# GpSimd adds the output parts and closes a pair's output later; VectorE's second step in another order

## What was changed

In step 1, for every slot:

- The two additions of the stored parts leave VectorE's `finish`. ScalarE scales the second part by `ratio` (ahead of its copies for the projection), GpSimd adds both parts (`sum_parts`), and VectorE waits for `y_sum`.
- GpSimd's gamma, beta and residual (`scale_and_add`) no longer follow `normalize` directly. They wait for `listing[0]`, which VectorE raises ahead of the first tile's eight searches in the next slot; `sum_parts` waits for `listing[1]`, ahead of the second tile's.
- VectorE takes both row maxima of the next pair between the two searches, makes the first guess for the next pair ahead of `window` and not inside it, and does the next pair's early probe between the two passes of `keep` and not behind them.
- SyncE stores the output of pair g-2 and reloads `xres` behind the loads of the parts. GpSimd's slots are written out and not looped.

```diff
--- before.py
+++ after.py
@@ -135,7 +135,6 @@
         yvar = sb("yvar", [P, TILES, 2])
         ystd = sb("ystd", [P, TILES])
         yrstd = sb("yrstd", [P, TILES])
-        cols = sb("cols", [P, 3, TILES])
         spare = w[:, 6 * CHUNK:]
         var = spare[:, 0:2 * NT].rearrange("p (t k) -> p t k", k=2)
         rstd = spare[:, 2 * NT:3 * NT]
@@ -229,6 +228,12 @@
         part_ready = sem("part_ready")
         part_stored = [sem(f"part_stored{a}") for a in range(TILES)]
         part_loaded = [sem(f"part_loaded{a}") for a in range(TILES)]
+        xres_loaded = [sem(f"xres_loaded{a}") for a in range(TILES)]
+        part_scaled = sem("part_scaled")
+        y_sum = sem("y_sum")
+        pool_scaled = sem("pool_scaled")
+        pool_summed = sem("pool_summed")
+        listing = [sem(f"listing{a}") for a in range(TILES)]
         aim_set = sem("aim_set")
         probed = sem("probed")
         y_var = sem("y_var")
@@ -381,8 +386,6 @@
                             load_queries(a, 1, 0)
                         load_slab(0, 0, 1, 0)
                         load_slab(0, 1, 1, 0)
-                    if step and end and (not isinstance(g, int) or g >= 2):
-                        store_out(g - 2)
                     if end:
                         for a in range(TILES):
                             t = TILES * (g - 1) + a
@@ -395,8 +398,11 @@
 
                                 wait(sp, y_ready, TILES * (g - 1) + a - TILES + 1)
                                 sp.dma_start(part[a][:, :], part_dram[bass.ds(t, 1)].rearrange("t p d -> p (t d)")).then_inc(part_loaded[a], 16)
-                                wait(sp, y_done, TILES * (g - 1) + a - TILES + 1)
-                                sp.dma_start(xres[a], x3[bass.ds(t, 1)].rearrange("t p d -> p (t d)")).then_inc(part_loaded[a], 16)
+                    if step and end:
+                        if not isinstance(g, int) or g >= 2:
+                            store_out(g - 2)
+                        for a in range(TILES):
+                            sp.dma_start(xres[a], x3[bass.ds(TILES * (g - 1) + a, 1)].rearrange("t p d -> p (t d)")).then_inc(xres_loaded[a], 16)
                     if begin:
                         for a in range(TILES):
                             for p in range(PARTS):
@@ -796,6 +802,10 @@
                         base = entries_before(step, g - 1) + TILES * PASSES
                         banks = BANKS_OUT[step]
                         if step:
+                            for a in range(TILES):
+                                act.wait_ge(part_loaded[a], 16 * g)
+                                act.activation(part[a][:, D:2 * D], part[a][:, D:2 * D], ACT.Copy,
+                                               scale=ratio[:, bass.ds(TILES * (g - 1) + a, 1)]).then_inc(part_scaled, 1)
                             for a in range(TILES):
                                 for k in range(banks):
                                     n = a * banks + k
@@ -889,22 +899,40 @@
                         for a in range(TILES):
                             t = per_tile(0, g + 1, a)
                             for i in range(2):
-                                part = slice(i * NT // 2, (i + 1) * NT // 2)
+                                half = slice(i * NT // 2, (i + 1) * NT // 2)
                                 wait(pool, cols_added[i], 16 * t)
-                                pool.dma_start(colacc[:, part, :], adjt[bass.ds(t, 1), :, part, :].rearrange("t p b n -> p (t b) n"),
+                                pool.dma_start(colacc[:, half, :], adjt[bass.ds(t, 1), :, half, :].rearrange("t p b n -> p (t b) n"),
                                                accum_op=ALU.add).then_inc(cols_added[i], 16)
-                    if end and step == 1:
-                        for a in range(TILES):
-                            n = 2 * (TILES * (g - 1) + a) + 1
-                            pool.wait_ge(y_ready, TILES * (g - 1) + a + 1)
-                            pool.wait_ge(part_loaded[a], 32 * g)
-                            pool.tensor_tensor(y[a], y[a], gb[:, 0, :], ALU.mult).then_inc(pool_chain, 1)
-                            pool.wait_ge(pool_chain, n + 1)
-                            pool.tensor_tensor(y[a], y[a], gb[:, 1, :], ALU.add).then_inc(pool_chain, 1)
-                            pool.wait_ge(pool_chain, n + 2)
+                    def scale_and_add(pair):
+                        for a in range(TILES):
+                            pool.wait_ge(y_ready, TILES * pair + a + 1)
+                            pool.wait_ge(xres_loaded[a], 16 * (pair + 1))
+                            pool.tensor_tensor(y[a], y[a], gb[:, 0, :], ALU.mult).then_inc(pool_scaled, 1)
+                            pool.wait_ge(pool_scaled, 2 * (TILES * pair + a) + 1)
+                            pool.tensor_tensor(y[a], y[a], gb[:, 1, :], ALU.add).then_inc(pool_scaled, 1)
+                            pool.wait_ge(pool_scaled, 2 * (TILES * pair + a) + 2)
                             pool.tensor_tensor(y[a], y[a], xres[a], ALU.add).then_inc(y_done, 1)
 
-                slots(slot, pool, step)
+                    def sum_parts(pair):
+                        for a in range(TILES):
+                            pool.wait_ge(op_copied, per_tile(1, pair, a) + 1)
+                            pool.wait_ge(part_scaled, TILES * pair + a + 1)
+                            pool.tensor_tensor(y[a], y[a], part[a][:, 0:D], ALU.add).then_inc(pool_summed, 1)
+                            pool.wait_ge(pool_summed, TILES * pair + a + 1)
+                            pool.tensor_tensor(y[a], y[a], part[a][:, D:2 * D], ALU.add).then_inc(y_sum, 1)
+
+                    if step == 1 and end:
+                        if g >= 2:
+                            if solve:
+                                pool.wait_ge(listing[0], g + 1)
+                            scale_and_add(g - 2)
+                        if solve:
+                            pool.wait_ge(listing[1], g + 1)
+                        sum_parts(g - 1)
+                        if not solve:
+                            scale_and_add(g - 1)
+
+                slots_in_line(slot, step)
 
 
         @block.vector
@@ -1175,11 +1203,14 @@
                         dve.drain()
                         return dve.value_load(flagm[0:1, 0:1], min_val=0, max_val=1)
 
-                    def collect(a):
+                    def collect(a, first=False):
 
                         dve.scalar_tensor_tensor(w[:, 0:N], es[a][:, 0:N], T["u"][:, a:a + 1], es[a][:, 0:N],
                                                  ALU.is_lt, ALU.mult, accum_out=T["W"][:, a:a + 1])
-                        dve.drain()
+                        if first and step:
+                            dve.drain().then_inc(listing[a], 1)
+                        else:
+                            dve.drain()
                         for i in range(SEGMENTS):
                             dve.max(found[:, a, 8 * i:8 * (i + 1)], w[:, i * SEG:min(N, (i + 1) * SEG)])
                         dve.drain()
@@ -1237,7 +1268,7 @@
                         dve.drain()
                         if first and end and step == 0:
                             finish(step, g)
-                        if first and begin:
+                        if first and begin and step == 0:
                             dve.wait_ge(e_ready, per_tile(step, g + 1, TILES))
                             together(first_guess())
                         dve.reg_mov(more, raise_flag(T["open"][:, :]))
@@ -1332,6 +1363,9 @@
                         for a in range(TILES):
                             dve.scalar_tensor_tensor(es[a][:, 0:N], es[a][:, 0:N], T["t"][:, a:a + 1], es[a][:, 0:N],
                                                      ALU.is_ge, ALU.mult, accum_out=T["mge"][:, a:a + 1])
+                            if begin and a < EARLY[step] - 1:
+                                dve.wait_ge(probed, PROBE_PASSES * (rounds(step, g + 1) + a + 1))
+                                together(early_probe(1 - par, a))
                         together(portions())
                         if step == 0:
                             dve.reg_mov(more, raise_flag(T["some"][:, :]))
@@ -1350,10 +1384,6 @@
                                     share(a)
                             dve.drain().then_inc(kept_ready, TILES)
                         else:
-                            if begin:
-                                for p in range(EARLY[step] - 1):
-                                    dve.wait_ge(probed, PROBE_PASSES * (rounds(step, g + 1) + p + 1))
-                                    together(early_probe(1 - par, p))
                             for a in range(TILES):
                                 share(a)
                                 dve.drain().then_inc(kept_ready, 1)
@@ -1367,15 +1397,7 @@
                                 dve.tensor_tensor(part[a][:, 0:D], part[a][:, 0:D], feat[:, t, 0:D].rearrange("p t d -> p (t d)"),
```

(25 more changed lines are left out.)

## The program it belongs to

```python
def _adj_from_feats(Xa, W1, W2, W3):
    logits = (Xa @ W1) @ W2 @ (Xa @ W3).T
    # keep, per row, the largest entries until their softmax sums to 0.9
    ...
    return softmax(masked, axis=1)
S = S + eye(n)
Rf = S / S.sum(axis=1, keepdims=True)
Rb = S / S.sum(axis=0)[:, None]
for s in range(2):
    A = _adj_from_feats(Xa, W1, W2, W3)
    Xf = Rf @ Xf;  Xb = Rb @ Xb;  Xa = A @ Xa
    Z = Z + (Xf @ U1[s] + Xb @ U2[s] + Xa @ U3[s])
Y = X + Z
return x + layernorm(Y) * gamma + beta
```

## Where the time went without the edit

| what | us |
|---|---|
| median of 3 runs (lowest, highest) | 2563.26 (2561.37, 2566.29) |
| the profiled execution, and its span | 2566.66, 2564.9 |
| busy over the span: PE, DVE, ACT, POOL | 2114.3, 2039.6, 1250.2, 126.9 |
| `normalize` of step 1 starts its two tile operations, first slot and last | 1417.68, 2557.50 |
| GpSimd's first operation of a pair, in order | 1418.18, 1511.35, 1634.31, 1756.90, 1849.64, 1944.39, 2037.41, 2131.16, 2224.09, 2316.84, 2438.91, 2520.17, 2557.99 |
| GpSimd's six operations of one pair | 1944.39 to 1949.01, 0.72 to 0.74 each |
| the eight searches of one tile (MAX8) | 4.04 together |
| the last ScalarE copy of logits in that slot, and the last copy of its output | 1981.17 to 1981.55, 1989.00 to 1989.38 |
| exponential of the second tile in that slot ends | 2000.24 |
| TensorE waits for `kept_ready`, 1450 to 2520 us | 110.8 in 4 waits, longest 35.6 |

### One profiled run, no edit

The page is one execution under the profiler, slowest core; times in us unless marked ns, Lnnn a source line. Parts: engine busy times, 40 slices in busy tenths (PEclk is TensorE's granted clock), DMA queues, the critical chain, the costliest instruction groups (busy, mean ns, idle before and its releaser), DMA issues.

```text
span 2564.9 us, 31349 instructions
## 1 busy us (share of the span) xinstructions
PE 2114.3 (82%) x8746; PEld 1503.5 (59%) x8746; DVE 2039.6 (80%) x5665; ACT 1250.2 (49%) x1756; POOL 126.9 (5%) x171
## 2 busy tenths in 40 slices
PE   2768994998999989706999999586998999999555
PEld 1447773777777778605455655445566566556245
DVE  1377887888777877884888988889889889889883
ACT  3444553554555555303355554444655655655321
POOL 1010000000000000000000000000000000000001
PEclk9989997999999999958999999797999999999877
DMA  4453443444445554100321121020211211211100
GB/s 121 113 133 77 113 106 88 96 114 98 106 102 125 125 127 95 50 0 27 113 71 45 42 63 52 22 58 17 74 33 41 74 34 40 74 48 33 34 17 21
DMA packets 95033, 180.94 MB, mean 71 GB/s; under 512 B 9440, under 2 KB 54944, under 8 KB 94880
## 3 DMA queue, kind: packets, MB, share of 16 engines
q1 hardware_dynamic: 87392, 135.07, 18.0%
q0 software_dynamic: 7488, 44.31, 9.0%
HBM read 158.89 MB, written 20.45 MB: 70 GB/s over the span
## 4 chain that ended last, share of the span: by engine, by line
DVE 48%; PE 28%; DVEq 7%; issue 7%; ACT 7%; DMA 3%; SPq 0%; POOL 0%; ACTq 0%; POOLq 0%
PE ax L500 14%; DVE e L1333 7%; DVE w L1036 6%; DVE found L1184 5%; DVE w L1180 4%; DVE negmax L990 4%; PE sg L647 3%; DVE e L1343 3%; PE tr L478 3%; DVEq L952 2%; ACT e L768 2%; DVEq L1182 2%; DVE w L1340 2%; PE lg L518 2%; PE lg L519 2%
## 5 line engine op out<-in xcount | busy, mean ns | idle before, releaser
L647 PE MATMUL sg<-feat,slab 128*128 128x257 f32 (+1 forms) x2704 | 902.2, 490 | 44.5 <-DMA slab<-in_adjt 39.8
L647 PEld LDWEIGHTS sg<-feat,slab 128*128 128x128 f32 x2704 | 508.9, 190 | 421.7 <-issue 326.2
L858 ACT ACTIVATE junk<-e,minus_t 128x3327 fp8e4<-128x3327 f32 x144 | 442.2, 3071 | 236.2 <-DVE minus_t L1029 150.6
L478 PE MATMUL tr<-ident,e 128*128 128x128 f32 x1352 | 207.0, 281 | 256.3 <-DVEq L1351 145.4
L775 ACT ACTIVATE e<-lg 128x512 f32<-128x512 f32 (+1 forms) x350 | 196.3, 565 | 437.5 <-PE lg L519 437.0
L707 ACT ACTIVATE pt<-tr 128x512 f32<-128x512 f32 (+1 forms) x442 | 238.0, 556 | 282.8 <-PE tr L478 282.1
L500 PE MATMUL ax<-xa,pt 128*128 128x256 f32 x1352 | 338.1, 394 | 45.4 <-ACT pt L707 45.4
L478 PEld LDWEIGHTS tr<-ident,e 128*128 128x128 f32 x1352 | 171.8, 145 | 303.9 <-DVEq L1351 111.0
L500 PE MATMUL ax<-feat,pt 128*128 128x256 f32 x1352 | 331.1, 387 | 6.1 <-ACT pt L707 6.1
L1036 DVE SCALAR_TENSOR_TENSOR w<-e,tx 128x3327 f32<-128x3327 f32 x84 | 309.4, 3684 | 7.5 <-issue 0.6
L500 PEld LDWEIGHTS ax<-xa,pt 128*128 128x128 f32 x1352 | 253.7, 197 | 82.7 <-ACT pt L707 34.9
(11 more groups left out here) (263 smaller groups left out, 1903.0 us busy)
## 6 DMA issues: line engine op xcount, KB each, us to landing
slab<-in_adjt SPq DMA_DIRECT2D x104, 448.0 KB, 3.4
xa<-in_adjt POOLq DMA_DIRECT2D x52, 832.0 KB, 8.6
slab<-in_adjt SPq DMA_DIRECT2D x104, 384.0 KB, 3.2
part_dram<-part SPq DMA_DIRECT2D x26, 256.0 KB, 4.0
part<-part_dram SPq DMA_DIRECT2D x26, 256.0 KB, 2.9
xa<-in_x SPq DMA_DIRECT2D x1, 3328.0 KB, 15.3
qh<-q_hi SPq DMA_DIRECT2D x52, 64.0 KB, 2.7
ql<-q_lo SPq DMA_DIRECT2D x52, 64.0 KB, 2.8
```

Of the source, the lines that this page charges most:

```text
L478: last = pe.transpose(tr[i][:, b * P:(b + 1) * P], s, ident[:, :])
L647: last = pe.matmul(dst, slab[p % 2][:, b, :], rhs, start=j == 0, stop=False)
L858: act.activation(junk[:, 0:N], es[a][:, 0:N], fn, bias=minus_t[:, a:a + 1], accum_out=into[:, a:a + 1], saturate=False).then_inc(probed, 1)
```

## Timing with the edit

The kernel now needs 1.5% less time.

| | us |
|---|---|
| before, median (lowest, highest) | 2564.14 (2561.37, 2566.29) |
| after, median (lowest, highest) | 2527.06 (2526.64, 2528.02) |
| ratio, with its 95% interval | 0.9853 (0.9841 to 0.9866) |
| the profiled execution after, and its span | 2526.74, 2525.0 |

The change makes the kernel 37.1 us faster, 1.47% by the ratio.

A forecast was written before the change was run, and what follows sets the result against it. The prediction took VectorE to bound step 1, TensorE close behind. Gains of 19 us (five slots), 10 (six ordinary) and 2 (before 1417 us), less 1 (last pair), made 30 us: 2534 us, range 2522 to 2550.

The forecast's parts named there:

- VectorE bounds step 1: In step 1 VectorE is the bound and waits for nobody in any slot; TensorE stands close behind.
- GpSimd slows VectorE's small operations: While GpSimd closes a pair, VectorE's chain of small operations takes 5.2 us instead of 3.1: 2.2 us a slot to gain.
- The searches hide GpSimd's work: VectorE's one-operand searches were expected not to be slowed by GpSimd, as the one-operand reciprocal kept its 0.17 us.
- The additions, 1.7 us a slot: The additions of the parts, 1995.97 to 1997.68, leave VectorE: 1.7 us a slot.
- The six ordinary slots, 10 us: In six ordinary slots in a row TensorE takes over as bound; 1.7 us a slot gained, 10 us together.
- The early probe, moved earlier, frees ScalarE and gains: In the six ordinary slots, ScalarE freed sooner removes most of TensorE's wait at the slot's head, some 3.5 us each.
- ScalarE's scalings cost TensorE 0.9 us a slot: Two new ScalarE scalings ahead of the projection's copies cost TensorE an estimated 0.9 us in ordinary slots.
- The five slots that VectorE bounds, 19 us: The first, three long and the 81 us slot give the whole 3.9 us each, about 19 us.
- The time before the first `normalize`, 2 us less: The slot before 1417 us was to give 2 us.
- The last pair, 1 us slower: At the last pair's output GpSimd's slower additions are exposed and cost 1 us.

## Looking back

### Why the prediction was right, and where its sum was wrong

The forecast was 2534 us, 30 us faster, and the kernel went from 2564.14 to 2527.06 us, 37.1 us faster, inside the range. The main cause is that VectorE, which bound step 1 (the second of the two), has 4.4 us less to do in each slot: 2.56 us because GpSimd's closing of a pair no longer overlaps VectorE's small two-operand operations, and 1.85 us because the additions of the stored parts have gone to GpSimd. In the six ordinary slots (about 93 us each before) TensorE's own 90.35 us then bind, so that only 3.3 us of the 4.4 come through. With only the closing moved the kernel took 2540.77 us (-23.3), with the additions moved as well and VectorE's old order kept 2524.93 us (another -15.8), and the new order alone gave nothing (2566.25 us beside 2564.03).

- **VectorE bounds step 1: right.** Before, between 1330 and 2500 us, VectorE waited for no other engine, and an ordinary slot was 93 us.
- **GpSimd slows VectorE's small operations: right, and a little too small.** I took 2.2 us a slot, by a chain elsewhere in the slot that is similar and not the same (3.1 us). The same chain took 5.23 us before and takes 2.67 us now. With the closing put back behind `normalize` it took 5.39 us, and the kernel 2546.94 us, 19.9 more than with the whole change.
- **The searches hide GpSimd's work: right.** Eight searches took 4.04 us alone and 4.04 us beside GpSimd. For the row maxima it is hardly tested: of two of them 0.5 us stood beside GpSimd. The hint stood in the trace before: a reciprocal kept its 0.17 us among operations stretched from 0.16 to 0.65 us. The Trainium skill, on the page "SBUF — State Buffer", section "Who interferes with whom", has the rule: a VectorE instruction with two SBUF inputs contends with a GpSimd instruction that reads SBUF, and one with at most one such input, outside the two-port modes, does not. The rows of the searches, of the reciprocal and of the lengthened two-operand operations agree with it.
- **The additions, 1.7 us a slot: right.** Ahead of the statistics VectorE now has 0.07 us where it had the additions and a small copy that they needed, 1995.90 to 1997.75 or 1.85 us. The sum from GpSimd came before the searches ended.
- **The six ordinary slots, 10 us: the step that failed.** They gave 19.9 us (559.9 to 540.0). The forecast had VectorE's slot fall to about 89 us, let TensorE take over, and credited 1.7 us a slot, which makes a slot of 91.6 us out of 93.3. That TensorE takes over is right: its slots are 90.35 us, and with ScalarE's scalings moved behind the projection's copies 89.6. But its slot was put too long. The forecast's own two terms, 3.5 us of wait at the head of a slot less 0.9 us for the scalings, leave 2.6 and not 1.7, and it gives no reason for the difference. It also left out what a wait costs behind itself. In the kernel before, these six waits were 1.3 to 5.4 us, 18.1 together (now 0.25 each), and behind the three longer ones TensorE's granted clock was 0.50, which is 1.2 of its 2.4 GHz: behind the wait of 5.44 us eight products took 3.78 us, behind one of 1.81 us they took 1.99. An estimate from these numbers is 16.6 us of waits and 3 x 1.8 of slower products less 6 x 0.75 for the scalings, 17.5 us; from slab end to slab end the six slots lost 17.7.
- **The early probe, moved earlier, frees ScalarE and gains: wrong as a cause.** With the new order alone TensorE's wait for ScalarE fell from 42.3 to 4.5 us and its wait for VectorE rose from 110.8 to 153.9 us. The wait was slack behind VectorE. With VectorE's old order put back into the changed kernel it took 2524.93 us, and the ordinary slots still reached 90.35 us.
- **ScalarE's scalings cost TensorE 0.9 us a slot: right, a little less.** They took 0.90 us ahead of the projection's copies; moved behind them they gave back 0.75 us in each ordinary slot, and the kernel took 2523.97 us.
- **The five slots that VectorE bounds, 19 us: too large.** These are the first slot between two `normalize`, the three long ones with a repeated search, and the one without a next pair. They gave 16.0 us. VectorE now waits for exponentials (13.6 us in eight slots), and the forecast had this wait in TensorE's slots only. Three of the eight waits, 1.28, 1.70 and 2.33 us, stand in slots that VectorE bounds: the long slot behind the ordinary ones saved only 1.5 us. Savings and these waits together are 21.3 us, 4.3 a slot. Four more ScalarE copies ahead of the projection raised the wait to 33.4 us in eleven slots and cost the kernel 18 us.
- **The time before the first `normalize`, 2 us less: measured 4.5, but not from the change alone.** The end of the first slab products of step 1, ahead of GpSimd's first new operation, was already 2.8 us earlier (1322.07 and 1319.28). In the six other kernels (each a part of the change put back, alone, moved or added to) that point lies between 1319.5 and 1323.3 us, so it moves by as much with kernels whose step 0 has the same work; what moves it was not tried.
- **The last pair, 1 us slower: right in kind, 0.5 us.** GpSimd adds the first tile's parts while TensorE still projects the second.

The forecast sum was 30 us. By the profiled spans the change gave 39.9 us: 9.9 more in the ordinary slots, 3 less in VectorE's own, 2.5 more before the first `normalize` and 0.5 at the end. By the medians it gave 37.1.

### What to carry to other kernels

Moving work off the bound engine pays by what that engine spends, its slowed neighbours included: look in the timeline for two-operand VectorE operations that are longer beside GpSimd's than alone, and put GpSimd's work under one-operand ones. A wait of an engine that is not the bound is no reserve to be won. Before crediting an earlier release, ask which engine has the longest slot; its own slot without waits, clock included, is the next bound. And when two engines are within 3% of each other (here 93 and 90.35 us a slot), what is put on a third (here ScalarE, half idle) can still land on the path of both.

### What the runs showed of the hardware

- Beside a running GpSimd `tensor_tensor` of 128x256 (0.72 to 0.87 us), most VectorE operations with two operands of 128x2 took 0.55 to 0.69 us instead of 0.15 or 0.16; a reciprocal and a `tensor_scalar` of 128x2 kept 0.15 to 0.17 us, and the searches (576 ns median in both kernels) their full speed. The length is that of a wait, which the kernel before shows:

```profile
1945.21 0.72 POOL L903 TENSOR_TENSOR fin<-fin,gb 128x256 f32<-128x256 f32 x1
1946.01 0.72 POOL L905 TENSOR_TENSOR fin<-fin 128x256 f32<-128x256 f32 x1
```

```profile
1945.07 0.15 DVE L1020 TENSOR_TENSOR small<-Z,excess 128x2 f32<-128x2 f32 x1
1945.29 0.66 DVE L1022 SCALAR_TENSOR_TENSOR small<-small 128x2 f32<-128x2 f32 x1
1945.87 0.15 DVE L1024 TENSOR_SCALAR tx<-tx 128x2 f32<-128x2 f32 x1
1946.10 0.65 DVE L1094 TENSOR_TENSOR tx<-small 128x2 f32<-128x2 f32 x1
```

GpSimd's two operations end at 1945.93 and 1946.73, VectorE's two long ones at 1945.95 and 1946.75. All six lengthened operations of this chain, one of only 0.41 us among them, end 0.01 to 0.02 us behind the end of a GpSimd operation, and a two-operand one that falls into the gap between two of GpSimd's, as at 1945.07, keeps 0.15 us. The same holds within 0.03 us for all 65 lengthened small operations of step 1 in that trace. So a small operation is not stretched by a factor: it takes what is left of GpSimd's.
- TensorE's granted clock was 0.50 behind the wait of 5.44 us, and the eight products there took 3.78 us; behind the wait of 1.81 us in the next slot it was 1.00 and they took 1.99 us. Windows (PEclk is the granted clock) and timeline of the kernel before:

```profile
core 0: us, PE busy (x) PEld busy (x) DVE busy (x) ACT busy (x) POOL busy (x), PEclk, DMA share, GB/s
...
1945.00:1948.20 3.20, 3.17 (x8) 2.54 (x9) 2.90 (x9) 0.46 (x1) 2.96 (x5) 0.50 0.12 41
1949.00:1954.00 5.00, 5.00 (x29) 4.36 (x28) 4.61 (x7) 2.17 (x4) 0.02 (x1) 1.00 0.55 173
2036.00:2040.00 4.00, 2.19 (x12) 1.75 (x10) 3.48 (x10) 2.48 (x4) 2.43 (x4) 1.00 0.28 99
```

```profile
1945.03 3.78 PE L500 MATMUL ax<-xa,pt 128*128 128x256 f32 x8 [5.44 <-ACT pt L707]
...
2038.04 1.99 PE L500 MATMUL ax<-xa,pt 128*128 128x256 f32 x8 [1.81 <-ACT pt L707]
```

The Trainium skill ("TensorE: Matmul & The Clock Gate", section "What's actually happening") has TensorE at 1.2 GHz when idle or cold and 2.4 GHz when warm; the granted clocks of 0.50 and 1.00 here agree. The rows also account for the lengths of two neighbouring ordinary slots of the kernel before: these two, 96.65 and 91.15 us between slab ends, differ by 5.5 us, of which 3.6 are the longer wait and 1.8 the slower products. Why longer and shorter waits took turns was not tried.
